# Three more early patch tiles in memory not yet in use, and the last seven second normalisations on GpSimd

### Which function is being tuned?

```python
h = patchify(x) @ W + b                       # 196 tokens of 256 per image
n = layernorm(h)
lq, lk, lv = split(n[..., :128] @ w_lqkv + b) # causal attention, 8 heads of 16
c = (n.reshape(B, T // 4, 4 * 256) @ w_comp + b_comp)[..., 128:]
gq, gk, gv = split(c @ w_gqkv + b)            # causal attention over 49 tokens
g = softmax(concat([local_out, global_out]) @ w_gate + b_gate)
h = h + concat([g0 * local_out, g1 * global_out])
n = layernorm(h)                              # the second normalisation
h = h + bitlinear(silu(bitlinear(n, w_gate)) * bitlinear(n, w_up), w_down)
# bitlinear: activations rounded to 8 bits by their row's maximum,
# weights rounded to -1, 0, 1 by the mean of their magnitudes
```

### What does the change do?

Three things are done. First, tiles 3, 4 and 5 of x get places of their own: two in the second half of `pt0` (which holds attention probabilities from slot 1 on), one in `aot` (local attention output); their loads wait for nothing, and from tile 6 on the rotation among three buffers goes on. The first users of those places wait until the tiles there have been split. Second, `normalise2` of tiles 18 to 24 is a GpSimd tensor_scalar in place of a ScalarE activation; the formula is the same. Third, the lists of calls of all engines are re-ordered. The DMA list loads the two FFN weights ahead of tiles 3 to 5, as it did ahead of tile 3, but the projection weights now behind them.

```diff
 XT = 3
+X_EARLY = 3
+N2_ACT = 18
+def x_slot(t):
+    return t if t < XT + X_EARLY else (t - X_EARLY) % XT
+def x_use(t):
+    return 1 if t < XT + X_EARLY else (t - X_EARLY) // XT + 1
+def x_before(t):
+    if t < XT + X_EARLY:
+        return -1
+    return t - XT if t >= 2 * XT + X_EARLY else t - XT - X_EARLY
...
+        x_spare = pt0[:, 1, :, :].rearrange("p h c -> p (h c)")
+        x_home = tuple(xt[:, b, :, :] for b in range(XT)) + tuple(
+            v.rearrange("p (k c) -> p k c", k=KP) for v in (x_spare[:, 0:KP * P], x_spare[:, KP * P:2 * KP * P], aot[:, 0:KP * P]))
...
             def load_x(t):
-                free(sp, S["x_lo_ready"], t - XT + 1)
+                free(sp, S["x_lo_ready"], x_before(t) + 1)
                 n = tile_rows(t)
-                sp.dma_start(xt[:, t % XT, :, 0:n], x[t, :, :, 0:n]).then_inc(S[f"x_in{t % XT}"], 16)
+                sp.dma_start(x_home[x_slot(t)][:, :, 0:n], x[t, :, :, 0:n]).then_inc(S[f"x_in{x_slot(t)}"], 16)
...
             load_tok(0)
+            load_x(0)
             load_tok(1)
-            load_x(0)
             load_tok(2)
             load_x(1)
             load_x(2)
             load_bias_tok()
             load_weight(0)
             load_weight(1)
-            load_proj()
             load_x(3)
             load_x(4)
+            load_x(5)
+            load_proj()
+            load_x(6)
+            load_x(7)
             load_qkv()
-            load_x(5)
+            load_x(8)
+            load_weight(2)
             load_comp()
-            load_x(6)
-            load_weight(2)
...
             turn_ln1(0, 4)
             turn_ln1(1, 5)
             weight_total(1, 6)
-            turn_ln1(2, 7)
-            setup(0)
-            embed_high(3, 1)
-            embed_low(3, 1)
-            embed_high(4, 2)
-            embed_low(4, 2)
+            embed_high(3, 7)
+            embed_low(3, 7)
+            embed_high(4, 0)
+            embed_high(5, 1)
+            embed_low(4, 0)
+            pe.wait_ge(S["h_ready"], 3)
+            setup(2)
+            embed_low(5, 1)
...
+            def normalise2(t):
+                b, s, i = in_batch(t)
+                n = tile_rows(t)
+                pool.wait_ge(S["nb2_ready"], b + 1)
+                if t == N2_ACT:
+                    free(pool, S["y2_ready"], t)
+                pool.tensor_scalar(y2[0:n, t % NPR, :], h[0:n, t % NH, :], rs2[0:n, s, i:i + 1], nb2[0:n, s, i:i + 1], ALU.mult, ALU.add
+                                   ).then_inc(S["y2_ready"], 1)
```

More of the change, by code:

```diff
@@ L276, in build @@
         bank = [ctx.enter_context(nc.psum_tensor(f"bank{i}", [P, 512], F32)) for i in range(8)]
-        S = {n: sem(n) for n in (*SEMAPHORES, *(f"x_in{t}" for t in range(XT)))}
+        S = {n: sem(n) for n in (*SEMAPHORES, *(f"x_in{t}" for t in range(XT + X_EARLY)))}
         x, o_dram = a["x"], out
@@ L866, in _ @@
-            project_global(0, 1)
-            score(0, 0, 7)
-            score(0, 1, 2)
+            turn_ln1(6, 0)
+            pe.wait_ge(S["h_ready"], 8)
+            embed_high(9, 4)
+            pe.wait_ge(S["bo_ready"], 1)
+            project_qk(2, 2)
+            pe.wait_ge(S["scaled"], 7)
+            compress(1, 5)
+            project_qk(3, 1)
+            project_global(0, 7)
+            embed_low(8, 6)
+            embed_low(9, 4)
+            project_v(1, 0)
+            score(0, 0, 3)
@@ new lines, in _ @@
+            project_global_values(0, 3)
+            pe.wait_ge(S["s_read"], 2)
+            embed_high(10, 5)
+            pe.wait_ge(S["s_read"], 3)
+            embed_high(11, 7)
+            embed_low(10, 5)
+            pe.wait_ge(S["s_read"], 4)
+            embed_high(12, 6)
+            pe.wait_ge(S["h_ready"], 11)
+            turn_ln1(7, 5)
+            pe.wait_ge(S["s_read"], 5)
+            score(0, 5, 4)
+            embed_low(11, 7)
+            pe.wait_ge(S["ln1t_ready"], 8)
+            turn_ln1(8, 5)
@@ new lines, in _ @@
+            pe.wait_ge(S["s_read"], 6)
+            score(1, 0, 4)
+            pe.wait_ge(S["rest_ready"], 3)
+            turn_ln1(9, 2)
+            embed_low(12, 6)
+            pe.wait_ge(S["gv_ready"], 1)
+            turn_shifts(0, 3)
+            pe.wait_ge(S["rest_ready"], 4)
+            score(1, 1, 1)
+            pe.wait_ge(S["ln1t_ready"], 9)
+            score(2, 0, 5)
+            pe.wait_ge(S["v_ready"], 2)
+            score(2, 1, 0)
+            pe.wait_ge(S["ln1t_ready"], 10)
@@ L995, in _ @@
[L995 to L1008 removed]
+            scores_t(1, 2, 7)
@@ new lines, in _ @@
+            pe.wait_ge(S["s_read"], 25)
+            turn_ln1(11, 1)
+            pe.wait_ge(S["exp_ready"], 11)
+            turn_ln1(12, 4)
+            pe.wait_ge(S["exp_ready"], 12)
+            scores_t(2, 4, 2)
+            pe.wait_ge(S["exp_ready"], 13)
+            scores_t(2, 5, 7)
+            pe.wait_ge(S["exp_ready"], 14)
+            weigh(1, 0, 5)
+            pe.wait_ge(S["s_read"], 26)
+            scores_t(3, 0, 6)
+            weigh(1, 1, 5)
+            pe.wait_ge(S["exp_ready"], 15)
@@ new lines, in _ @@
+            pe.wait_ge(S["s_read"], 29)
+            scores_t(4, 3, 6)
+            pe.wait_ge(S["s_read"], 30)
+            scores_t(4, 4, 5)
+            pe.wait_ge(S["s_read"], 31)
+            scores_t(4, 5, 7)
+            weigh(3, 1, 1)
+            pe.wait_ge(S["exp_ready"], 25)
+            weigh(4, 0, 3)
+            pe.wait_ge(S["s_read"], 32)
+            project_v(3, 0)
+            weigh(4, 1, 3)
+            turn_shifts(5, 6)
+            pe.wait_ge(S["rest_ready"], 8)
+            turn_out(3, 2)
@@ new lines, in _ @@
+            turn_out(4, 5)
+            score(6, 0, 7)
+            score(6, 1, 1)
+            score(7, 0, 3)
+            pe.wait_ge(S["sh_read"], 6)
+            score(7, 1, 6)
+            pe.wait_ge(S["gv_ready"], 2)
+            turn_heads(3, 4)
+            pe.wait_ge(S["v_ready"], 4)
+            score(7, 2, 0)
+            score(7, 3, 2)
+            pe.wait_ge(S["ao_ready"], 5)
+            turn_ln1(13, 5)
+            pe.wait_ge(S["s_read"], 33)
+            turn_heads(4, 7)
+            pe.wait_ge(S["s_read"], 34)
@@ new lines, in _ @@
+            score(7, 4, 1)
+            pe.wait_ge(S["aot_ready"], 4)
+            project_out(3, 4)
+            pe.wait_ge(S["s_read"], 35)
+            scores_t(5, 0, 3)
+            pe.wait_ge(S["s_read"], 36)
+            project_out(4, 6)
+            scores_t(5, 1, 7)
+            pe.wait_ge(S["ln1t_ready"], 14)
+            scores_t(5, 2, 5)
+            pe.wait_ge(S["exp_ready"], 29)
+            project_out(5, 3)
+            pe.wait_ge(S["s_read"], 37)
+            scores_t(5, 3, 0)
@@ L1200, in _ @@
+            pe.wait_ge(S["ot_ready"], 8)
+            turn_out(7, 1)
+            pe.wait_ge(S["zt_ready"], 4)
+            pe.wait_ge(S["s_read"], 52)
+            up(3, 0, 6, 3)
+            pe.wait_ge(S["sg_ready"], 6)
+            scores_t(8, 0, 5)
+            pe.wait_ge(S["ao_ready"], 7)
+            scores_t(8, 1, 2)
+            pe.wait_ge(S["ao_ready"], 8)
+            scores_t(8, 2, 1)
+            pe.wait_ge(S["aot_ready"], 6)
+            scores_t(8, 3, 4)
             pe.wait_ge(S["prod_ready"], 5)
+            scores_t(8, 4, 7)
@@ new lines, in _ @@
+            scores_t(8, 5, 6)
+            pe.wait_ge(S["dn_read"], 1)
+            turn_heads(6, 4)
+            pe.wait_ge(S["sg_ready"], 8)
+            scores_t(9, 0, 2)
+            pe.wait_ge(S["h_ready"], 15)
+            turn_heads(7, 0)
+            embed_low(15, 7)
+            pe.wait_ge(S["prod_ready"], 7)
+            embed_high(16, 3)
+            pe.wait_ge(S["prod_ready"], 8)
+            turn_z(4, 1)
+            pe.wait_ge(S["exp_ready"], 50)
+            scores_t(9, 1, 6)
+            pe.wait_ge(S["aot_ready"], 7)
@@ new lines, in _ @@
+            weigh(9, 0, 2)
+            pe.wait_ge(S["aot_ready"], 9)
+            turn_ln1(16, 4)
+            weigh(9, 1, 2)
+            down(4, 7)
+            project_out(9, 3)
+            pe.wait_ge(S["h_ready"], 18)
+            down(5, 5)
+            pe.wait_ge(S["ot_ready"], 10)
+            turn_out(9, 2)
+            embed_low(18, 1)
+            embed_low(19, 0)
+            pe.wait_ge(S["ln1t_ready"], 17)
+            turn_heads(9, 4)
+            pe.wait_ge(S["v_ready"], 5)
+            score(10, 0, 6)
@@ new lines, in _ @@
+            pe.wait_ge(S["dn_read"], 5)
+            score(10, 1, 7)
+            score(10, 2, 2)
+            pe.wait_ge(S["h_ready"], 19)
+            score(10, 3, 1)
+            pe.wait_ge(S["aot_ready"], 10)
+            project_out(10, 4)
+            pe.wait_ge(S["pr_ready"], 10)
+            project_out(11, 3)
+            pe.wait_ge(S["dn_read"], 6)
+            compress(4, 5)
+            pe.wait_ge(S["s_read"], 53)
+            turn_ln1(17, 6)
+            pe.wait_ge(S["s_read"], 54)
@@ new lines, in _ @@
+            project_global_values(2, 2)
+            pe.wait_ge(S["sg_ready"], 18)
+            scores_t(10, 1, 0)
```

(269 more changed lines are left out.)

2595 lines of the change are left out of this document (1110 added, 1485 removed).

### What did one profiled run look like?

The page is one execution under the profiler, slowest core; times in us unless marked ns, Lnnn a source line. Parts: engine busy times, 40 slices in busy tenths (PEclk is TensorE's granted clock), DMA queues, the critical chain, the costliest instruction groups (busy, mean ns, idle before and its releaser), DMA issues. The chain is left out here.

```text
span 357.0 us, 9495 instructions; the slowest of 8 cores (354.2 to 357.0 us)
## 1 busy us (share of the span) xinstructions
PE 316.5 (89%) x3248; PEld 245.6 (69%) x3248; DVE 271.4 (76%) x731; ACT 245.1 (69%) x509; POOL 197.1 (55%) x420
## 2 busy tenths in 40 slices
PE   0959999999999999999999999999999998857854
PEld 0939988788887678778848776888767766623432
DVE  0697886668288997867699888843999986888980
ACT  3224653245657899997678883667579999668962
POOL 6031798865558521498967875464745222474233
PEclk9976999999999999999999999999999999967988
DMA  7997878532534323269804556245251324202462
GB/s 198 235 236 270 174 146 176 133 51 80 130 83 119 40 86 62 55 123 123 184 26 100 92 134 115 45 95 92 68 117 25 61 60 91 32 15 52 83 132 67
DMA packets 57457, 37.55 MB, mean 105 GB/s; under 512 B 37074, under 2 KB 53442, under 8 KB 57026
## 3 DMA queue, kind: packets, MB, share of 16 engines
q1 hardware_dynamic: 57410, 36.95, 47.3%
HBM read 15.02 MB, written 3.21 MB: 51 GB/s over the span
## 5 line engine op out<-in xcount | busy, mean ns | idle before, releaser
L2635 DVE TENSOR_REDUCE nmax<-bank 68x2 f32<-68x392 f32 (+2 forms) x104 | 57.3, 591 | 4.4 <-PE bank L686 1.5
L805 PE MATMUL bank<-w_up,zt 128*128 128x512 bf16 (+1 forms) x200 | 51.9, 399 | 4.7 <-ACT zt L2033 3.1
L1978 ACT ACTIVATE pt<-bank 128x392 f32<-128x392 f32 (+2 forms) x112 | 45.5, 471 | 8.2 <-PE bank L721 3.3
L582 PE MATMUL bank<-w_hi,x_hi 128*128 128x256 f32 (+1 forms) x150 | 40.9, 307 | 9.2 <-ACT w_hi L1882 8.7
L2508 DVE TENSOR_TENSOR prod<-bank,sg 128x512 f32<-128x512 f32 (+1 forms) x50 | 33.1, 682 | 10.0 <-ACT sg L2044 9.9
L585 PE MATMUL bank<-w_lo,x_hi 128*128 128x256 f32 (+1 forms) x150 | 39.4, 297 | 0.4 <-DVE w_lo L2508 0.4
L805 PEld LDWEIGHTS bank<-w_up,zt 128*128 128x128 bf16 (+1 forms) x200 | 18.6, 101 | 27.5 <-issue 7.7
L582 PEld LDWEIGHTS bank<-w_hi,x_hi 128*128 128x128 f32 (+1 forms) x150 | 30.5, 203 | 9.8 <-ACT x_hi L1890 8.7
L2044 ACT ACTIVATE sg<-bank,au 128x512 f32<-128x512 f32 (+1 forms) x50 | 33.3, 694 | 3.8 <-PE bank L805 3.6
L3357 POOL TENSOR_TENSOR x_lo<-xt,x_hi 128x768 fp32r<-128x768 f32 (+1 forms) x18 | 33.4, 1861 | 0.9 <-ACT x_hi L1890 0.8
L1890 ACT CAST x_hi<-xt 128x768 fp32r<-128x768 f32 (+1 forms) x25 | 20.4, 821 | 18.6 <-DMA xt<-in_x 14.5
(11 more groups left out here) (170 smaller groups left out, 889.7 us busy)
## 6 DMA issues: line engine op xcount, KB each, us to landing
xt<-in_x SPq DMA_DIRECT2D x24, 384.0 KB, 4.8
qs<-part SPq DMA_DIRECT2D x48, 98.0 KB, 3.6
ks<-part SPq DMA_DIRECT2D x48, 98.0 KB, 3.7
out<-res SPq DMA_DIRECT2D x24, 128.0 KB, 2.0
gks<-gpart SPq DMA_DIRECT2D x24, 49.0 KB, 2.2
gqs<-gpart SPq DMA_DIRECT2D x24, 49.0 KB, 2.4
prod<-in_ffn_gate SPq DMA_DIRECT2D x1, 1024.0 KB, 13.9
pr_room<-in_ffn_up SPq DMA_DIRECT2D x1, 1024.0 KB, 15.6
```

The costliest lines, as they stand in the source:

```text
L582: mm(o, x_hi[:, t % XB, k, 0:n], w_hi[:, k, :], start=(k == 0), stop=False)
L805: m = mm(bank[b][0:n, :], zt[:, t % 2, k, 0:n], w_up[:, k, c:c + HALF], start=(k == 0), stop=(k == 1))
L1978: act.activation(dst, src, ACT.Exp, scale=HD ** -0.5).then_inc(S["exp_ready"], 1)
L2635: dve.tensor_reduce(o, i, AX_X, ALU.max, negate=True).then_inc(S["s_read"], 1)
```

### How long did it take before?

| what | value |
|---|---|
| time, median of 3 runs | 358.92 us (357.45 to 360.29) |
| the profiled execution | 358.82 us, span of its slowest core 357.0 us (others from 354.2 us) |
| TensorE (PE) matmul busy | 316.5 us, 89% of the span |
| VectorE (DVE) busy | 271.4 us, 76% |
| ScalarE (ACT) busy | 245.1 us, 69% |
| GpSimd (POOL) busy | 197.1 us, 55% |
| mean granted TensorE clock, slowest core | 0.966 of full speed |
| HBM read, written | 15.02 MB, 3.21 MB |

### What was predicted before the run?

The prediction took TensorE to set the pace from 80 us on, with no engine full in the last 50 us. It summed 358.9 - 3 (early) - 1.5 (late) = 354.4 us, with a range of 349.5 to 360.0 us.

### Did it help?

New time over old: 1.0048, so close to no change.

The changed kernel takes 360.73 us (median; 359.12 to 362.83), the kernel before 358.92 us (357.45 to 360.29). The ratio is 1.0048, with a 95% interval from 1.0029 to 1.0067: the change makes the kernel slower, by about half a per cent.

What follows compares the result with a forecast made beforehand.

Steps and rivals of the forecast that it cites:

- The middle, put at nothing: Between the early part and the last 50 us: no term in the sum, as TensorE sets the pace from 80 us.
- TensorE sets the pace from 80 us on: From 80 us: TensorE, busy 39.63 of 40 us between 80 and 120 us, hands earlier lost time on to the end.
- Early, about 3 us: Around 20 to 40 us: about 3 us gained, of 3.5 us of waits and 4.4 us of clock.
- TensorE's two waits near 20 us: Around 20 us: waits of 1.72 and 1.79 us, which embedding of tiles 3 to 5 can partly fill.
- the clock between 20 and 40 us: Granted clock of 0.74, about 4.4 us of full-speed work lost; it may fall later or for less time.
- the hand-over: From 80 us to the end: time TensorE loses earlier is handed on, so the early 3 us count in full.
- Late, 1.5 us of the 3.7: Last 50 us: ScalarE sheds about 3.7 us; 1.5 us counted, as VectorE soon takes over as the limit.
- the seven normalisations: Late: ScalarE loses seven normalisations to GpSimd; three took 1.60 us, so seven about 3.7 us.
- the 554 ns of the forecast: Late: a normalisation costs about 554 ns on GpSimd.
- The room on GpSimd: Late: GpSimd has room for the normalisations, being busy 5.09 of 10 us between 320 and 330 us.
- no engine full in the last 50 us: Last 50 us: no engine is full, so the change acts there; ScalarE 8.70, VectorE 8.83 of 10 us cited.
- The way to the slower side: Late: in-order GpSimd delays normalised tiles, PE waits some 5 us more, early gain 1 us; about 363 us; over 1% slower: 0.12.

### Why was the prediction wrong?

The prediction was 354.4 us, from three parts: 3 us gained early, 1.5 us gained late, and nothing for the re-ordered middle. The kernel took 360.73 us, 6.3 us more. About 3.9 us of that are the collisions described next, and some 2.4 us are gains that fell short.

- **The main cause.** The change is slower because its new order puts a 128x3 VectorE instruction, the last step of the scale factors of tiles 6 to 8, where GpSimd begins its 1.80 us low part of tile 20 (the subtraction that leaves x less its rounded high part, on 128x768 numbers). On four of eight cores the two collided: VectorE's took 1.84 us in place of 0.15 us, and ended with GpSimd's. The quantised tile came later by that much, TensorE idled 1.92 us for it, and on three of the four cores its granted clock was then 1.2 GHz for 3.4 us. Near 201 us these four cores met a second collision of 1.8 us, in the same chain of the next three tiles. From the first collision to the end they took 3.4 us more than the other four (179.1 for 175.7 us in the mean), and the time is that of the slowest core: their mean span was 357.8 us, the others' 354.4 us. With one wait that holds GpSimd's instruction behind VectorE's, and no other edit, both collisions near 180 and 201 us were gone and the kernel took 0.994 of the time before, for 1.0048 without the wait: 3.9 us of 358.9.
- **The middle, put at nothing.** The step that failed is that TensorE sets the pace from 80 us on, so that a new order of the other engines costs nothing there. That was read between 80 and 120 us, where TensorE was busy for 39.63 of 40 us. Between 160 and 200 us it was busy for 37.87 of 40 us before the change and for 36.54 after, and it waited for a chain that ran through a nearly empty instruction.
- **"Early, about 3 us."** The prediction let the early tiles fill TensorE's two waits near 20 us and handed the gain on to the end. Neither wait was filled: they measured 2.71 and 1.80 us for 1.72 and 1.79 us. The split of tile 3 did begin sooner, at 23.1 us for 25.3 us (mean of the cores), and the clock between 20 and 40 us was 0.83 for 0.74, as expected. But the embedded tile 3 was written at 30.6 us for 30.7 us, and the first attention score was reduced at 54.4 us for 54.6 us: of the 3 us, 0.2 us was there. So the hand-over failed too, and the trace shows what stood in its way: VectorE was busy for 11.75 of the 12 us from 20 to 32 us, for 10.84 us before, and the low part and the embedded output of each tile queue on it between the weight preparation. That VectorE is the bound there is read from the trace and wasn't tried by a run. The early places aren't useless: in the new order, with three places in all, the kernel took 364.05 us. With the projection weights loaded late and the old order of the engines, early tiles alone took 360.69 us, since ScalarE waited 2.90 us for those weights ahead of tile 3.
- **"Late, 1.5 us of the 3.7."** ScalarE did shed the seven normalisations, and GpSimd's 559 ns per tile met the 554 ns of the forecast. The sign was wrong: with that move alone the kernel took 360.65 us, 1.5 us more than before. The room on GpSimd was counted as free because it was idle for half of the 10 us from 320 us on. But its instructions can also hold up VectorE's: a 128x3 scaling took 1.63 us for 0.16 us, on all cores, and VectorE fell 1.5 us further behind at that one instruction. That is seen in the trace; no run moved the normalisations and kept the collision away. In the new order, which places the calls otherwise, the move does no harm that shows: the old order up to 180 us and the new one behind it, with the move, took 357.96 us, a ratio of 0.998 whose interval reaches 1. The prediction also called no engine full in the last 50 us, but before the change VectorE and ScalarE were busy for 9.68 and 9.70 of the 10 us from 330 us on (core 4: PE, PEld, DVE, ACT and POOL busy, PEclk, DMA share, GB/s):

```profile
330.00:340.00 10.00, 8.21 (x48) 4.17 (x47) 9.68 (x25) 9.70 (x19) 2.48 (x5) 1.00 0.44 86
```

- **The way to the slower side.** The prediction had a way to end slower, at 363 us. It named GpSimd, and late tiles on it, but as a queue: its calls in order, with an early gain of 1 us. What happened was a VectorE instruction held for the length of GpSimd's, in a stretch that the move of the normalisations doesn't touch.
- **What would have been left.** With the first collision kept away the gain is 0.6%, about half of the 1.3% that was forecast. So the forecast was too high by a factor of two even without the collision.

The Trainium skill, on its page "SBUF — State Buffer", section "SBUF: two separate sides", says that VectorE and GpSimd share a pair of ports under an exclusive lock, which one of them holds for a whole instruction while the other is blocked. It names two kinds of VectorE instruction that need the pair: those in a two-port performance mode, and those with two inputs in SBUF. The traces agree with the lock: the scaling ended 0.02 to 0.03 us behind GpSimd's instruction each time that it was held, and GpSimd's took 1.80 to 1.82 us on all eight cores, with VectorE held beside it or not. Which of the two kinds the scaling is, with its one tensor input, no row shows.

Still open is how often other executions meet the collision; it was counted in one profiled execution of each kernel. The spans of the other executions fit it: 352.4 to 361.0 us over the thirteen of the changed kernel, 351.8 to 356.4 us over the seven with the wait. Why core 6 met the first collision and kept its clock near 182 us wasn't tried.

### What carries over to other kernels?

When a re-ordered kernel loses on some cores and gains on others, look for one instruction whose length differs between cores, not for a changed average. A tiny VectorE instruction that ends with its GpSimd neighbour is the sign, but every core of the kernel before had eight of them: it counts only where another engine waits for what it gives. Idle time of GpSimd isn't free room: count what its long instructions do to short VectorE ones on the critical chain, and hold the long one back with a wait where it has slack. Before counting a gain from earlier data, look at every engine's share in that stretch: here VectorE was at 98% while TensorE waited.

### What did the runs show of the hardware?

A VectorE instruction on 128x3 floats can be held for the whole of a GpSimd instruction: 1.84 us for 0.15 us, beside 1.80 us. The profile books the time as VectorE's busy time, not as idle, so no list of waits shows it; VectorE's busy time grew from 271.4 to 274.2 us with the same 731 instructions.

The outcome can differ between cores that run the same program on data of the same size, and the starts in the profile don't tell it. On core 5 the instruction began 0.73 us ahead of GpSimd's long one and took 0.15 us; on core 4 the two began within 0.02 us and it took 1.84 us. But on core 1 too they began within 0.02 us, and there it took 0.15 us:

```profile
177.03 0.15 DVE L2761 TENSOR_SCALAR zq<-zq 128x3 f32<-128x3 f32 x1
...
177.05 1.82 POOL L3391 TENSOR_TENSOR x_lo<-xt,x_hi 128x768 fp32r<-128x768 f32 x1
```

A collision can be followed by a lower clock, and costs without it too. On core 4 TensorE was idle for 1.92 us and busy for 2.86 of 5 us, and its granted clock fell to the lower level there and nowhere else between 29 and 311 us. Core 6 idled as long (1.93 us) at a clock of 1.00, and was 1.3 us ahead of the cores with the lower clock 40 VectorE instructions later. It kept such a lead up to about 290 us and lost it behind that: from the collision to its end it took 179.0 us, they 178.8 to 179.3 us. So how much of the fall of the clock is left in the kernel's time isn't shown.
